# Roots, v rows, local products, zeros and expert weights: five changes of order in a transformer and mixture-of-experts kernel on 8 cores

### What is the reference?

```python
def block(x):                        # x: 8 x 4096 tokens x 1024
    h = ln(x)                        # the outer norm
    n = ln(h)
    q, k, v = elu(n @ Wq.T) + 1, elu(n @ Wk.T) + 1, n @ Wv.T     # 16 heads of 64
    kv = einsum('bhnd,bhne->bnde', k, v)
    attn = einsum('bhnd,bnde->bhne', q, kv) / einsum('bhnd,bnd->bhn', q, k.sum(heads))
    h = h + attn @ Wo.T
    h = h + gelu(ln(h) @ Wfc.T) @ Wproj.T
    x = x + h
    y = ln(x)                        # mixture of experts, top 2 of 8
    shared = (silu(y @ Sg) * (y @ Su)) @ Sd
    routed = sum over the 2 experts e of score_e * ((silu(y @ G[e]) * (y @ U[e])) @ D[e])
    return x + shared + routed
```

### What does the change do?

The roots of block 0 (s1) stand ahead of the issues of the weight casts (wq) in GpSimd's stream, and the casts of q and k have a semaphore for each half. The v rows come back in 4 transfers instead of 32 for each block, with the same elements. In each step of stage A, m2 stands ahead of m1. The zeros go to s_ys in 39 pieces spread over stage B instead of in one store. The expert weights are issued as weg of tile i, wed of tile i - 1, weu of tile i, instead of weg, weu, wed of tile i. (The schedule steps are shared by all engines, so the first and third part move the steps in every stream.)

```diff
+def dram(ap, off, dims):
+
+    APc = type(ap)
+    return APc(ap.tensor, ap.offset + off, [list(d) for d in dims])
...
-    s += [("lxo", 0, j) for j in range(NT)] + [("wq",)]
-    s += [("s1", 0, j) for j in range(NT)] + [("n1", 0, j) for j in range(NT)] + [("low",)]
+    s += [("lxo", 0, j) for j in range(NT)]
+    s += [("s1", 0, j) for j in range(NT)] + [("wq",)] + [("n1", 0, j) for j in range(NT)] + [("low",)]
...
             if c >= 0:
+                if u >= 2:
+                    s.append(("m2", c, u - 2))
                 if u % 2 == 0:
                     s.append(("m1", c, u // 2))
-                if u >= 2:
-                    s.append(("m2", c, u - 2))
...
+                def expert_weights(gpsimd, k, i):
+
+                    dst, src = ((weg, s_eg), (weu, s_eu), (wed, s_ed))[k]
+                    gpsimd.indirect_dma_start(
+                        dst[:, :], None, src[:, :], bass.IndirectOffsetOnAxis(ap=idx[:, i:i + 1], axis=0),
+                        bounds_check=last_row, oob_is_err=False).then_inc(ld_we[k], 16)
...
-                                                 in_=mkap(wa_i[k], [[DM, NCH], [1, 512]], off=half * 512)).then_inc(done, 16)
+                                                 in_=mkap(wa_i[k], [[DM, NCH], [1, 512]], off=half * 512)).then_inc(done[half], 16)
...
-                            gpsimd.wait_ge(st_zero, 16)
+                            gpsimd.wait_ge(st_zero, 16 * ntile)
...
-                        for k, (dst, src) in enumerate(((weg, s_eg), (weu, s_eu), (wed, s_ed))):
-                            if i > 0:
-                                gpsimd.wait_ge(pe_done, end("pe", (("eg", i - 1, NCH - 1), ("eu", i - 1, NCH - 1),
-                                                                  ("ed", i - 1, TS // 128 - 1))[k]))
...
+                        if i > 0:
+                            gpsimd.wait_ge(pe_done, end("pe", ("eg", i - 1, NCH - 1)))
+                        expert_weights(gpsimd, 0, i)
+                        if i > 1:
+                            gpsimd.wait_ge(pe_done, end("pe", ("ed", i - 2, TS // 128 - 1)))
+                        if i > 0:
+                            expert_weights(gpsimd, 2, i - 1)
+                            gpsimd.wait_ge(pe_done, end("pe", ("eu", i - 1, NCH - 1)))
+                        expert_weights(gpsimd, 1, i)
+                        if i == ntile - 1:
+                            gpsimd.wait_ge(pe_done, end("pe", ("ed", i - 1, TS // 128 - 1)))
+                            expert_weights(gpsimd, 2, i)
...
+                zeros = {}
+                for i in range(ntile):
+                    k = 1 + i * (tiles - 2) // ntile
+                    zeros.setdefault((k // NT, k % NT), []).append(i)
...
                             for par in range(2):
-                                for hp in range(NCH):
-                                    c0, p0 = hp * 128 + par * 64, par * 64 + hp * 8
-                                    sync.dma_start(
-                                        out=mkap(v3[p0:p0 + 8, :], [[65, 32], [1, 64]], off=half * 32 * 65),
-                                        in_=s_v[r0:r0 + 256, c0:c0 + 64].rearrange("(t g) e -> t g e", t=8, g=32)
-                                    ).then_inc(ld_v3, 16)
+                                sync.dma_start(
+                                    out=mkap(v3[par * 64:par * 64 + 64, :], [[65, 32], [1, 64]], off=half * 32 * 65),
+                                    in_=dram(s_v, r0 * DM + par * 64, [[128, NCH], [32 * DM, 8], [DM, 32], [1, 64]])
+                                ).then_inc(ld_v3, 16)
...
-                        if b == 0 and j == NT - 1:
-                            sync.dma_start(out=s_ys.rearrange("(p r) n -> p r n", p=128, r=ntile * TS // 128),
-                                           in_=mkap(zero[:], [[0, ntile * TS // 128], [1, DM]])).then_inc(st_zero, 16)
+
+                        for i in zeros.get((b, j), []):
+                            sync.dma_start(out=s_ys[i * TS:(i + 1) * TS, :].rearrange("(p r) n -> p r n", p=128, r=TS // 128),
+                                           in_=mkap(zero[:], [[0, TS // 128], [1, DM]])).then_inc(st_zero, 16)
...
-                            tensor.wait_ge((cast_q, cast_k)[u % 8], 16 * (u // 8 + 1))
+                            tensor.wait_ge((cast_q, cast_k)[u % 8][u // 8], 16)
...
-                            tensor.wait_ge(ld_v3, 64 * 8 * (blk + 1))
+                            tensor.wait_ge(ld_v3, 64 * (blk + 1))
```

More of the change, by code:

```diff
@@ L345, in build_nc @@
         consts = sem("consts")
-        cast_q, cast_k, cast_v, cast_o = sem("cast_q"), sem("cast_k"), sem("cast_v"), sem("cast_o")
+        cast_q, cast_k = ([sem(f"cast_{n}{k}") for k in range(2)] for n in "qk")
+        cast_v, cast_o = sem("cast_v"), sem("cast_o")
         cast_fc, cast_pj, cast_s, cast_e = sem("cast_fc"), sem("cast_pj"), sem("cast_s"), sem("cast_e")
@@ L562, in _ @@
                         if b >= 2 and j == 0:
-                            sync.wait_ge(ld_v3, 64 * 8 * (b - 1))
+                            sync.wait_ge(ld_v3, 64 * (b - 1))
                         sync.wait_ge(act_done, end("act", st))
```

### What does the profiler show before the change?

The page is one execution under the profiler, slowest core; times in us unless marked ns, Lnnn a source line. Parts: engine busy times, 40 slices in busy tenths (PEclk is TensorE's granted clock), DMA queues, the critical chain, the costliest instruction groups (busy, mean ns, idle before and its releaser), DMA issues.

```text
span 3561.2 us, 48819 instructions; the slowest of 8 cores (3499.3 to 3561.2 us)
## 1 busy us (share of the span) xinstructions
PE 3110.2 (87%) x17703; PEld 1647.7 (46%) x17968; DVE 1033.1 (29%) x2105; ACT 898.6 (25%) x1505; POOL 428.1 (12%) x430
## 2 busy tenths in 40 slices
PE   0687878787899699999999999988899998999999
PEld 0233333333434344444444445766667666744444
DVE  1255655464511111111121321212122211234433
ACT  0344555454512112212321111111111111211111
POOL 0011221110200000000000231111111111112210
PEclk9899999999999899999999999999999999999999
DMA  7577766668579764766566665344443344246632
GB/s 127 56 99 149 145 139 142 106 136 214 168 184 231 197 118 102 135 130 102 113 125 177 213 204 181 95 108 137 129 142 117 116 119 129 81 167 216 223 123 98
DMA packets 326926, 506.97 MB, mean 142 GB/s; under 512 B 215843, under 2 KB 236323, under 8 KB 314278
## 3 DMA queue, kind: packets, MB, share of 16 engines
q1 hardware_dynamic: 269334, 306.63, 31.3%
q0 software_dynamic: 40720, 188.81, 25.4%
q10 hardware_dynamic: 16640, 8.39, 0.9%
HBM read 589.66 MB, written 247.99 MB: 235 GB/s over the span
## 4 chain that ended last, share of the span: by engine, by line
PE 72%; DMA 10%; SPq 7%; issue 4%; DVE 2%; DVEq 2%; another core or an unknown queue 1%; ACT 1%; POOL 1%; ACTq 0%; POOLq 0%
PE ps L949 13%; PE ps L873 13%; PE ps L861 12%; PE ps L918 12%; PE ps L965 8%; SPq L579 6%; PE ps L930 6%; DMA weg<-s_eg,idx 4%; DMA xa<-x 3%; PE ps L788 3%; PE ps L776 3%; PE ps L747 1%; DVEq L1198 1%; DMA s_v<-vs 1%
## 5 line engine op out<-in xcount | busy, mean ns | idle before, releaser
L873 PE MATMUL ps<-wpj,hid 128*128 128x512 bf16 x2004 | 461.4, 386 | 11.8 <-ACT hid L1065 8.4
L861 PE MATMUL ps<-x2T,wfc 128*128 128x512 bf16 x1998 | 447.8, 380 | 6.9 <-DMA wfc<-s_fc 3.9
L949 PE MATMUL ps<-yT,weg 128*128 128x256 bf16 x2496 | 302.0, 286 | 78.8 <-DMA weg<-s_eg,idx 78.2
L873 PEld LDWEIGHTS ps<-wpj,hid 128*128 128x128 bf16 x2048 | 199.1, 99 | 256.9 <-issue 37.9
L949 PEld LDWEIGHTS ps<-yT,weg 128*128 128x128 bf16 x2496 | 254.6, 102 | 122.6 <-issue 82.8
L861 PEld LDWEIGHTS ps<-x2T,wfc 128*128 128x128 bf16 x2048 | 197.2, 98 | 235.4 <-issue 8.3
L949 PE MATMUL ps<-yT,weu 128*128 128x256 bf16 x2496 | 278.8, 273 | 0.0
L1089 ACT ACTIVATE mid<-ps 128x256 bf16<-128x256 f32 x312 | 119.9, 384 | 609.0 <-PE ps L949 609.0
L965 PE MATMUL ps<-wed,mid 128*128 128x512 bf16 x1209 | 267.3, 379 | 3.1 <-DVE mid L1369 1.1
L776 PE MATMUL ps<-xnT,wa 128*128 128x512 bf16 x985 | 253.7, 406 | 9.8 <-ACT xnT L988 4.4
L1065 ACT ACTIVATE hid<-ps,vecs_s 128x512 bf16<-128x512 f32 x256 | 175.2, 687 | 344.2 <-PE ps L861 334.7
(11 more groups left out here) (130 smaller groups left out, 2838.9 us busy)
## 6 DMA issues: line engine op xcount, KB each, us to landing
s_yo<-io SPq DMA_DIRECT2D x78, 512.0 KB, 2.7
io<-s_x SPq DMA_DIRECT2D x44, 512.0 KB, 6.4
s_ys<-zero SPq DMA_DIRECT2D x1, 19968.0 KB, 119.5
xo<-x SPq DMA_DIRECT2D x32, 512.0 KB, 12.5
s_r<-xo SPq DMA_DIRECT2D x32, 512.0 KB, 7.2
xr<-s_r SPq DMA_DIRECT2D x32, 512.0 KB, 6.9
s_x<-xr SPq DMA_DIRECT2D x32, 512.0 KB, 4.3
s_eg<-gw POOLq DMA_DIRECT2D x8, 2048.0 KB, 21.0
```

Of the source, the lines that this page charges most:

```text
L861: mm = tensor.matmul(out=ps[b][:], lhsT=wfc[:, w0:w0 + 128], rhs=cols(x2T, c), start=c == 0, stop=c == NCH - 1)
L873: tensor.matmul(out=ps[b][:], lhsT=cols(hid, c, j), rhs=wpj[:, c * DM + half * 512:c * DM + half * 512 + 512], start=c == 0, stop=False)
L949: mm = tensor.matmul(out=ps[b][:, 0:TS], lhsT=w[:, c * DM + f * 128:c * DM + (f + 1) * 128], rhs=y[:, c * TS:(c + 1) * TS], start=c == 0, ...
```

### What were the times without the change?

| what | value |
|---|---|
| time, median of 3 runs | 3554.63 us (3551.76 to 3697.55) |
| profiled execution: its own time | 3562.71 us |
| profiled execution: span, slowest core (8 cores: 3499.3 to 3561.2) | 3561.2 us |
| TensorE busy | 3110.2 us, 87% |
| VectorE, ScalarE, GpSimd busy | 29%, 25%, 12% |
| granted TensorE clock, 8 cores | 0.960 to 0.969 |
| DMA packets; of these under 512 B | 326926; 215843 |
| the store of zeros, s_ys<-zero, 19968 KB, issue to landing | 119.5 us |
| chain that ended last: PE, DMA, SyncE's queue | 72%, 10%, 7% |
| of that chain: line 579, the issues of the v rows | 6% |
| of that chain: the DMA weg<-s_eg,idx | 4% |

### What did the forecast say?

TensorE, busy 3110 of 3561 us, was taken to bound the kernel, so only idle time could be won: 30 + 45 + 30 + 35 + 65 = 205 us, cut to 185, giving 3370 us, range 3310 to 3455.

### What happened to the run time?

The kernel now needs 3.9% less time.

The changed kernel takes 0.9606 of the time of the kernel before (95% interval 0.9569 to 0.9644), which is 3.6% to 4.3% faster: 3410.32 us (median of 3408.55, 3410.32 and 3420.11) against some 3553 us. Executions in which one die (cores 0 to 3 or 4 to 7) was granted a lower TensorE clock than the other are left out of the times, only the die concerned is left out of means over cores, and since the profile of the changed kernel was taken in such an execution, its rows are of cores 0 to 3 alone.

The account below looks back on a forecast made before the run.

Parts of the forecast that it names:

- Start: Roots ahead of casts: transposes begin near 35 us, v products still wait for the casts; 30 of 78.5 us won.
- v rows and order of the local products: Attention blocks: fewer issues on SyncE's queue win 45 of 77.6 us, the other order 30 of 73.2 us behind ob.
- Zeros: Store of 20 MB in 39 pieces leaves the next loads alone: 35 of 59.7 us at yb.
- Experts: 14 waits, 78.2 us: weg asked for one down product earlier, not behind wed; only the longest leaves a rest; 65 us.
- The sum: 30 + 45 + 30 + 35 + 65 = 205 us, taken as 185 us for shorter waits elsewhere or a lower clock.
- The rival that the prediction named: Four transfers no faster than 32, queues crowded; only start and experts give some 60 us: 3495 us; within 2%, chance 0.06.

### Why the range held, and which step failed

**What made the kernel faster.** The order of the expert weights: alone on the kernel before it took 95 us from the mean core span (the mean over the cores of all executions that count), and the stage of the experts fell from 906 to 815 us. TensorE had waited 14 times on each core for the gate weights (weg) of an expert, because they were asked for too late: 5 us before they were needed, in the case looked at, where 13 us before in the changed kernel left no wait. Then the zeros, 37 us: no run takes them alone, but the MLP stage took 1020 us in both kernels that had the expert order or the roots alone, and 981 to 984 us in all that had the zeros in pieces. Then the roots, 23 us alone. 95 + 37 + 23 = 155 us, and the kernel with just these three parts is 3532.8 - 3376.6 = 156 us below the kernel before. The v rows and the order of the local products together add nothing that could be measured.

**Start, forecast 30 us: right in its size.** The forecast had TensorE, VectorE and ScalarE stand behind the casts, and the weights as the limit once the roots came first. So it was: the transposes came 63 us earlier, at 20.6 us instead of the forecast 35, and then the q and k products waited for their weights. Measured 27 us at the first v product and 23 us at the end with this part alone. One reading was off: GpSimd did not issue casts for 55 us. Its six issues took 4.8 us, and the time behind them, 55 to 59 us, it stood without work.

**v rows and order of the local products, forecast 45 + 30 us: this is the step that failed.** The prediction took the 27.77 us in which 32 issues hold SyncE's queue as the price of issuing, said that the packets stay as small and only the issuing goes, and credited that with 45 us. Both parts undone together left the mean core span as it was (3376.6 and 3382.0 us). With 4 transfers of the same small packets the v rows were issued by 18.6 us instead of 27.6, but the next issue then stood for 6.2 us instead of 0.5, and the input rows xa landed 40.4 us after the first v issue instead of 40.5. With the same bytes in 4 transfers of large packets the issues took 2.5 us, xa landed at 30.1 us and the kernel was 56 us shorter. So the small packets were what the queue stood for, and fewer instructions moved that time to the next issue. The other part, the new order, was mis-sized: with 4 transfers it is worth 25 to 34 us, with 32 it is worth nothing (mean core spans of 3376.6 us with the old order and 3386.8 us with the new one), so it mostly mends what the 4 transfers bring. With 4 transfers and the old order VectorE waited 62 us for xa instead of 34 and TensorE 82 us for ob instead of 56, against 13 us saved on the v rows, and xa landed at 43.3 us instead of 39.9. That the transfers of 2048 packets each are what delays xa is an argument from these numbers; no run took it by itself, and why the new order of products mends it stays open.

**Zeros, forecast 35 us: right.** The forecast was that pieces leave the next loads alone where one 20 MB store does not. Measured 37 us in the MLP stage. The cause is sharper than the forecast had it: the issue behind the 20 MB store took 104 to 115 us, so for that long no load or store of any kind left SyncE.

**Experts, forecast 65 us: the mechanism right, the term too small.** The forecast was that weg, asked for earlier and no longer behind the down weights, takes away all but a rest of the waits. The waits, 62 to 78 us, were read correctly, but each of them also sent TensorE to the lower clock for part of the 64 products behind it: 8.72 us instead of 7.15 in one such group, 22.3 us over the 14 waits of one core. An idle gap in TensorE was priced at its own length, and on that core it cost a third more.

**The sum.** The forecast had 205 us, cut to 185, for 3370 us; the measured time is 3410 us, a gain of 140 us. The 75 us that did not come were partly paid by the 26 to 30 us more of the experts, and with 7 us less at the start and 2 us more at the zeros that makes the 155 us of the mean core; the slowest core gained 15 us less than that. The range to 3455 us held because of that and because of the 20 us taken off the sum, not because each step was right, and this is luck in part. The rival that the prediction named, that the four transfers are handled no faster than 32, came true in what it meant for the time; it also supposed that pieces of zeros and expert loads would crowd the queues, and that did not happen.

### What carries over to other kernels?

Before merging transfers to free a queue, ask what the issue times measure: where an issue takes far longer than that of a transfer of few large packets on the same queue (here 18.57 against 2.34 us for four), it stands for packets, and the time saved on such issues can come back in the next one (6.2 instead of 0.5 us). Larger packets were what took it away. Price a wait of the matrix engine with the slower products behind it, by comparing such a group with one that had no wait. And when several parts act on the same wait, undo them together as well as singly: here the single undos said 8 and 34 us, and the pair -5 us with an error of 6.

### What did the runs show that was not expected?

Two neighbouring cores do not take the same time. In the executions of the first series of the changed kernel, 16 pairs of cores 0 and 1, 2 and 3, 4 and 5 or 6 and 7, one core of each pair was 28.7 us or more shorter than the other, in the mean 3350.6 against 3396.8 us, and which one it was changed from execution to execution (3357.1 and 3399.2, then 3418.6 and 3365.6 for cores 0 and 1). In the profiled execution the difference arises in the attention stretch: 814.4, 865.7, 809.3 and 863.4 us on cores 0 to 3, while the MLP took 984.4, 983.8, 983.4 and 975.9. The metric takes the slower of each pair, so about 23 us of the time, half of the difference, is this unevenness. What decides it is not known.

An indirect load whose indices are all out of bounds is not free of waiting. The 14 waits for weg on a core of the kernel before come in seven pairs, 25 to 30 us apart, which is one tile, and the second of each stands in the tile after a change of expert, where nothing has to be moved. In one such pair on core 1 the real load of wed was issued at 2469.29 us, the empty one of weg at 2470.55, and TensorE could go on with the weg products only at 2479.36, after 3.84 us of waiting, though weg itself had been in place since the tile before.
